# Up weights made in half-channel units two column tiles wide, inputs waiting in weight places, and denominators inverted from a seed

## The diff under test

- An up unit was one hidden tile of 128 by all 512 channels. It is now two hidden tiles by half of the channels, so its LoRA product is two matmuls of 256 columns where it was four of 128. Units come in the order up, up, down, down. The host lays out the quantised weights and scales accordingly.
- Token tiles of pairs 1 and 2 for the first statistics, pair 1 by channels, and LoRA columns wait in places of weights that are written late (up_hi, up_lo, dn_hi) and not in x_odd and x_even. The writers of these weights wait until the places are read.
- For u = 0, 1 and 2 the reciprocal of the denominator on VectorE is replaced by exp(-ln(den)) on ScalarE and one Newton step on VectorE, which gives the negative of the inverse; the residuals subtract. From u = 3 on the reciprocal stays, placed as before.
- Work is moved in program order on all engines for u = 1 and 2. normal for u = 2 is on VectorE alone, the statistics for u = 2 and 3 come early, output(0) is inside the second norm, and TensorE's variance(2) is issued at step 12 of u = 1 and no longer after its last down block.

```diff
+def is_down(n):
+    return n % 4 >= 2
+
+def unit(n):
+    return n // 4 * 2 + n % 2
+
+def up_part(i):
+    return slice(i % 2 * (KT // 2), (i % 2 + 1) * (KT // 2)), slice(i // 2 * 2 * P, (i // 2 + 1) * 2 * P)
...
-        cols_raw = x_even[0:LORA, :, :]
+        cols_raw = up_lo_place[0:LORA, :, HID - CUT:]
+        tokens1 = [dn_hi_place[:, HT - 2 * JT + j, :] for j in ALL]
+        tokens2 = [up_hi_place[:, j, HID - CUT:] for j in ALL]
+        z1 = [dn_hi_place[:, HT - JT + c, :] for c in range(KT)]
...   # SyncE
+            for c in range(KT):
+                load_channels(0, 0, c)
+            load_v(1, SECOND, 0)
             load_weights(6)
             load_weights(7)
-            load_v(1, SECOND, 0)
             load_v(1, SECOND, 1)
+            for j in ALL:
+                load_tokens(1, j, tokens1[j])
             load_weights(8)
             load_weights(9)
-            sp.wait_ge(nt_done, KT)
-            for j in (0, 1):
-                load_tokens(1, j, x_odd[:, j, :])
...
-            sp.wait_ge(bn1_done, JT + 2)
-            for j in (2, 3):
-                load_tokens(1, j, x_odd[:, j - 2, :])
...   # ScalarE
+            def seed(u, js, c):
+                done = KT * u + c
+                place, of = mix[:, c, :], den[:]
...
+                act.wait_ge(den_done, done + 1)
+                nc.scalar.activation(place, of, ACT.Ln).then_inc(log_done, 1)
+                act.wait_ge(log_done, done + 1)
+                nc.scalar.activation(place, place, ACT.Exp, scale=-1.0).then_inc(inv_done, 1)
...   # VectorE
+            def refine(u, js, c):
...
+                dve.wait_ge(inv_done, done + 1)
+                nc.vector.tensor_tensor(of, of, guess, ALU.mult).then_inc(ref_done, 1)
+                dve.wait_ge(ref_done, 2 * done + 1)
+                nc.vector.scalar_tensor_tensor(out=of, in0=of, scalar=-2.0, in1=guess, op0=ALU.add,
+                                               op1=ALU.mult).then_inc(ref_done, 1)
...   # VectorE, the order in the loop of u = 0
             prepare_up(3)
-            numerator(1, SECOND, 1)
+            stats1(2, ALL, tokens1[:2], range(0, 2))
             prepare_dn(3)
-            stats1(2, ALL, [x_odd[:, j, :] for j in (0, 1)], range(0, 2))
-            denominator(1, SECOND, 2)
+            stats1(2, ALL, tokens1[2:], range(2, 4))
             prepare_up(4)
...
-            stats1(2, ALL, [x_odd[:, j, :] for j in (0, 1)], range(2, 4))
...
+            prepare_up(11)
+            normal1(1, bc_of(1))
+            prepare_dn(11)
+            denominator(2, ALL, 0)
...   # TensorE, a weight unit
-                if n % 2 == 0:
-                    for k in range(KT):
-                        last = nc.tensor.matmul(bank[:, k * P:(k + 1) * P], rows[:, 0, k * P:(k + 1) * P], col,
-                                                start=False, stop=(k == KT - 1), skip_group_check=True)
+                if not is_down(n):
+                    ks, _ = up_part(i)
+                    a = i // 2 % 2 * 2 * P
+                    for k in (ks.start, ks.start + 1):
+                        part = slice(k % 2 * 2 * P, (k % 2 + 1) * 2 * P)
+                        last = nc.tensor.matmul(bank[:, part], rows[:, 0, k * P:(k + 1) * P], cols[:, q, a:a + 2 * P],
+                                                start=False, stop=(k % 2 == 1), skip_group_check=True)
...   # TensorE, up(u, js, i) and down(u, js, i)
                 if js == FIRST:
-                    pe.wait_ge(wlo_done, 2 * i + 1)
+                    pe.wait_ge(wlo_done, i // 2 * 4 + 2)
...
-                    pe.wait_ge(wlo_done, 2 * i + 2)
+                    pe.wait_ge(wlo_done, i // 2 * 4 + i % 2 + 3)
...   # TensorE, the loop of u = 1
-                if i == 13:
+                if i == 9:
                     pe.wait_ge(ones_done, 1)
                     mean(2)
+                if i == 12:
+                    variance(2)
             down(1, SECOND, HT - 2)
             down(1, SECOND, HT - 1)
-            variance(2)
```

More of the change, by code:

```diff
@@ L108, in sem @@
             return ctx.enter_context(nc.semaphore(name))
+        with ExitStack() as before:
+            up_hi_place = before.enter_context(nc.sbuf_tensor("up_hi_place", [P, KT, HID], F32))
+            up_lo_place = before.enter_context(nc.sbuf_tensor("up_lo_place", [P, KT, HID], F32))
+            dn_hi_place = before.enter_context(nc.sbuf_tensor("dn_hi_place", [P, HT, D], F32))
         up_hi = sb("up_hi", [P, KT, HID], F32R)
@@ L288, in build @@
         weight_bank = [y1[0], y1[1]] + [acc[2], acc[3]] * (HT - 1)
-        n_bank = [y1[0], turn[0], turn[1], y1[1]]
+        n_bank = [y1[0], acc[0], acc[1], y1[1]]
         block = ctx.enter_context(nc.Block())
@@ L379, in _ @@
             load_v(1, SECOND, 2)
-            for n in range(10, 14):
+            for n in range(10, 12):
+                load_weights(n)
+            for c in range(KT):
+                load_z(1, c, z1[c])
+            for n in range(12, 15):
                 load_weights(n)
             load_v(1, SECOND, 3)
-            for n in range(14, 18):
+            for n in range(15, 18):
                 load_weights(n)
-            sp.wait_ge(bn1_done, JT + 2)
-            for j in (2, 3):
-                load_tokens(1, j, x_odd[:, j - 2, :])
@@ L388, in _ @@
-            for n in range(18, 22):
+            sp.wait_ge(bn1_done, 2 * JT)
+            for j in ALL:
+                load_tokens(2, j, tokens2[j])
+            for n in range(18, 20):
                 load_weights(n)
[L390 to L394, removed]
+            sp.wait_ge(nt_done, KT)
             spread(1, bc_of(1))
-            for n in range(26, 2 * HT):
+            for n in range(20, 26):
@@ L397, in _ @@
                 load_weights(n)
             load_v(2, ALL, 0)
+            for n in range(26, 28):
+                load_weights(n)
             load_v(2, ALL, 1)
[L400 to L403, removed]
+            for n in range(28, 2 * HT):
+                load_weights(n)
             sp.wait_ge(nt_done, 2 * KT)
-            for j in (0, 1):
-                load_tokens(2, j, x_odd[:, j + 2, :])
@@ L407, in _ @@
[L407 to L411, removed]
+            for c in (2, 3):
+                load_channels(1, 1, c)
+            sp.wait_ge(z1_done, KT)
             for c in (0, 1):
-                load_channels(1, 1, c)
-            sp.wait_ge(bn1_done, 3 * JT)
-            for c in (2, 3):
                 load_channels(1, 1, c)
@@ L617, in weight_centre @@
             def weight_centre(n):
-                i = n // 2
-                raw = (wq_dn if n % 2 else wq_up)[:, i % 2, :]
-                act.wait_ge((qdn_in if n % 2 else qup_in)[i % 2], 16 * (i // 2 + 1))
+                i = unit(n)
+                raw = (wq_dn if is_down(n) else wq_up)[:, i % 2, :]
+                act.wait_ge((qdn_in if is_down(n) else qup_in)[i % 2], 16 * (i // 2 + 1))
                 nc.scalar.activation(raw, raw.bitcast(I32), ACT.Copy, bias=-ZERO).then_inc(centred, 1)
             def weight_hi(n):
-                i = n // 2
+                i = unit(n)
                 act.wait_ge(wt_done, n + 1)
-                if n % 2 == 0:
-                    nc.scalar.activation(up_hi[:, :, i * P:(i + 1) * P],
-                                         weight_bank[n][:].rearrange("p (k h) -> p k h", h=P),
+                if is_down(n) and i == HT - 2 * JT:
+                    act.wait_ge(bn1_done, 2 * JT)
+                if not is_down(n) and i == HT - CUTS:
+                    act.wait_ge(bn1_done, 3 * JT)
+                if is_down(n) and i >= HT - JT:
+                    act.wait_ge(z1_done, i - (HT - JT) + 1)
+                if not is_down(n):
+                    ks, hs = up_part(i)
+                    nc.scalar.activation(up_hi[:, ks, hs], weight_bank[n][:].rearrange("p (k h) -> p k h", k=KT // 2),
                                          ACT.Copy).then_inc(whi_done, 1)
@@ L646, in exp_c @@
                 w = u - 2
-                if c < 2:
-                    act.wait_ge(zd_done, 2 * w + c + 1)
-                else:
-                    act.wait_ge(zp_done, 2 * w + c - 1)
+                if first:
+                    act.wait_ge(z1_done, c + 1)
+                elif c < 2:
+                    act.wait_ge(zd_done, 2 * (w - 1) + c + 1)
+                else:
+                    act.wait_ge(zp_done, 2 * (w - 1) + c - 1)
+                if c >= 2:
                     act.wait_ge(den_done, KT * u + c - 1)
-                if first:
+                elif first:
                     act.wait_ge(nlo_done, 2 * KT)
@@ L755, in _ @@
             exp_k(3)
+            weight_hi(3)
+            weight_centre(5)
+            exp_scaled(1, SECOND, 0)
+            cols_split(1)
+            for k in range(KT):
+                norm_hi(0, FIRST, k, n_bank[k])
+            kv_scaled(1, SECOND, 0)
+            exp_scaled(1, SECOND, 1)
+            seed(1, SECOND, 0)
             act.wait_ge(bias_up_in, 16)
@@ L786, in _ @@
```

(134 more changed lines are left out.)

230 lines of the change are left out of this document (136 added, 94 removed).

## What the kernel has to compute

```python
def _wkv(time_decay, time_first, k, v):
    w = -jnp.exp(time_decay)
    u = time_first
    ...
    def step(carry, kv_t):
        aa, bb, pp = carry
        kt, vt = kv_t
        ...
        y_t = (e1 * aa + e2 * vt) / (e1 * bb + e2)
        ...
def _L0_ffn_ref(x1, ...):
    w_up = dequant4bit(w_up_q, w_up_scale).T          # (q - 7.5) * scale, blocks of 64
    y1 = x1 @ w_up + b_up + x1 @ w_up_lora_a @ w_up_lora_b
    x2 = jax.nn.relu(y1)
    w_down = dequant4bit(w_down_q, w_down_scale).T
    y2 = x2 @ w_down + b_down + x2 @ w_down_lora_a @ w_down_lora_b
    return y2
x = x + _L0_xattn_ref(16, 256, 512, ..., _layernorm(x, axis=-1), ctx_2048)
x = x + _L0_ffn_ref(_layernorm(x, axis=-1), ...)
```

## The kernel as it stood

| | us |
|---|---|
| median of 3 runs | 824.01 (823.31 to 824.31) |
| the profiled execution | 823.98 |
| its span in the trace | 822.2 |
| TensorE busy | 769.4 (94%) |
| VectorE busy | 556.4 (68%) |
| ScalarE busy | 323.2 (39%) |
| GpSimd busy | 326.5 (40%) |

### Profiler output for the unedited kernel

One profiled execution on the slowest core, in us unless ns is written; L12 is line 12 of the kernel. 1 busy time (PEld: TensorE's weight loads), 2 busy tenths in 40 slices (PEclk: granted clock), 3 DMA queues, 4 the chain that ended last, 5 costly groups with the idle time before them and its releaser, 6 DMA issues.

```text
span 822.2 us, 10838 instructions
## 1 busy us (share of the span) xinstructions
PE 769.4 (94%) x3740; PEld 638.2 (78%) x3740; DVE 556.4 (68%) x726; ACT 323.2 (39%) x560; POOL 326.5 (40%) x297
## 2 busy tenths in 40 slices
PE   2398979969999999999999999999999999999998
PEld 2387968967888888888888888888888888888886
DVE  7889549967894599658884799469974799430001
ACT  3276643444424433434334433434343432431221
POOL 5356836513542174225442364217432453212221
PEclk9999989998999999999999999999999999999999
DMA  7245543005300511013300530032200500010001
GB/s 237 66 132 150 150 153 87 18 1 180 103 0 1 169 61 51 0 51 127 102 0 0 179 102 0 0 123 93 65 0 2 189 13 0 0 52 0 1 1 51
DMA packets 34605, 55.72 MB, mean 68 GB/s; under 512 B 8112, under 2 KB 9136, under 8 KB 34576
## 3 DMA queue, kind: packets, MB, share of 16 engines
q1 hardware_dynamic: 34576, 55.37, 21.5%
HBM read 46.94 MB, written 8.42 MB: 67 GB/s over the span
## 4 chain that ended last, share of the span: by engine, by line
PE 81%; DVE 12%; issue 3%; POOL 2%; DMA 1%; ACT 1%; SPq 0%; DVEq 0%; POOLq 0%; ACTq 0%
PE y L1276 13%; PE y L1278 13%; PE acc L1294 13%; PE y L1279 13%; PE acc L1296 13%; PE acc L1295 13%; DVE past L922 3%; DVE den L948 2%; DVE den L942 1%; DVE kv L935 1%; PE acc L1221 1%; DVE st L908 1%; DMA x_odd<-in_x 1%; DVE mix L959 1%; DVE up_lo L885 0%
## 5 line engine op out<-in xcount | busy, mean ns | idle before, releaser
L522 POOL TENSOR_TENSOR h_lo<-relu,h_hi 128x512 fp32r<-128x512 f32 (+1 forms) x137 | 174.6, 1276 | 378.0 <-ACT relu L723 352.6
L1276 PE MATMUL y<-n_hi,up_hi 128*128 128x512 f32 (+1 forms) x576 | 215.0, 373 | 8.8 <-DVE n_lo L1057 6.7
L717 ACT ACTIVATE h_hi<-y,bias_up 128x512 fp32r<-128x512 f32 (+1 forms) x144 | 92.1, 639 | 324.4 <-PE y L1279 322.9
L1294 PE MATMUL acc<-h_hi,dn_hi 128*128 128x512 f32 (+1 forms) x576 | 214.0, 372 | 0.3 <-POOL h_lo L522 0.3
L1278 PE MATMUL y<-n_lo,up_hi 128*128 128x512 f32 (+1 forms) x576 | 214.1, 372 | 0.0
L1279 PE MATMUL y<-n_hi,up_lo 128*128 128x512 f32 (+1 forms) x576 | 214.1, 372 | 0.0
L1296 PE MATMUL acc<-h_lo,dn_hi 128*128 128x512 f32 (+1 forms) x576 | 212.5, 369 | 0.0
L1295 PE MATMUL acc<-h_hi,dn_lo 128*128 128x512 f32 (+1 forms) x576 | 212.4, 369 | 0.0
L1276 PEld LDWEIGHTS y<-n_hi,up_hi 128*128 128x128 f32 x576 | 109.2, 190 | 30.3 <-DVE n_lo L1057 7.1
L1278 PEld LDWEIGHTS y<-n_lo,up_hi 128*128 128x128 f32 x576 | 109.2, 190 | 21.0
L1279 PEld LDWEIGHTS y<-n_hi,up_lo 128*128 128x128 f32 x576 | 109.2, 190 | 20.9
(11 more groups left out here) (136 smaller groups left out, 707.6 us busy)
## 6 DMA issues: line engine op xcount, KB each, us to landing
vin<-in_ctx_t SPq DMA_DIRECT2D x28, 256.0 KB, 4.8
mix<-in_x_t SPq DMA_DIRECT2D x28, 256.0 KB, 3.4
x_odd<-in_x SPq DMA_DIRECT2D x20, 256.0 KB, 4.0
wq_up<-in_q_up SPq DMA_DIRECT2D x16, 256.0 KB, 2.8
wq_dn<-in_q_dn SPq DMA_DIRECT2D x16, 256.0 KB, 2.8
x_even<-in_x_t SPq DMA_DIRECT2D x16, 256.0 KB, 3.5
x_odd<-in_x_t SPq DMA_DIRECT2D x16, 256.0 KB, 3.3
out<-x_even SPq DMA_DIRECT2D x16, 256.0 KB, 5.2
```

What stands on the lines that cost most here:

```text
L522: nc.gpsimd.tensor_tensor(h_lo[s][:, part], relu[:, relu_columns(js, i)], h_hi[s][:, part].bitcast(F32), ALU.subtract).then_inc(hlo_done, 1)
L717: nc.scalar.activation(h_hi[s][:, part], y1[i % 2][:, cols], ACT.Relu, bias=bias_up[:, i:i + 1]).then_inc(hhi_done, 1)
L1276: nc.tensor.matmul(y1[i % 2][:, cols], up_hi[:, k, cut], n_hi[:, k, cols], start=(k == 0), stop=False)
L1294: nc.tensor.matmul(bank, dn_hi[:, i, cut], hi, start=begins, stop=False, skip_group_check=js != ALL)
```

## On the chip

About level: a run takes 0.35% less time than it did.

| | before | after |
|---|---|---|
| median, 7 runs each | 823.9 us (823.2 to 824.6) | 821.19 us (819.0 to 822.01) |
| ratio | | 0.9965 (95% interval 0.9953 to 0.9976) |
| the profiled execution / its span | 823.98 / 822.2 us | 821.58 / 819.6 us |
| TensorE busy | 769.4 us | 767.4 us |
| VectorE busy | 556.4 us | 554.3 us |

The kernel is 0.35% faster, about 2.7 us, where 21 us were forecast. The rows of the table that tell most are the last two. The loop of u = 0 became 5.7 us longer (85.0 us before, 90.6 us after) and that of u = 1 became 5.7 us shorter (60.1 and 54.4 us), so the ramp that the change reworks ends where it did.

A forecast was written before the change was run, and what follows sets the result against it. TensorE was taken to bound the kernel, with an interrupted ramp before about 190 us. Terms 6.3 + 6 + 3 + 1.5 + 3 + 2 = 22 us, less about 1 taken back, gave 803 us, 796 to 813.

The forecast's parts named there:

- the two stops of TensorE that it was expected to remove: TensorE's waits of 6.3 us behind the late token tile and 6.7 us at the ramp's end; 6.3 and 6 counted.
- The late token tile: Ramp: VectorE waits 8.1 us for a pair 1 token tile, stopping TensorE; loading it early wins 6.3 us.
- The stop ahead of pair 1's first up block: Ramp's end: TensorE waits 6.7 us for pair 1's first n_lo; VectorE's chain starting earlier wins 6 us.
- The LoRA product: TensorE, 16 up units: two matmuls instead of four save at most 3.8 us, of which 3 counted.
- The start: The 40 us before the first up block: short operations replacing VectorE's reciprocals win about 1.5 us.
- Of the other 9 us of idle in the ramp I expect 3 back: Ramp: of TensorE's 9 us of idle besides the two large waits, 3 us were expected back.
- The clock: Ramp: TensorE's clock no longer falls to 0.95 and 0.83 around the two stops, worth 2 us.
- ScalarE's new seeds and coarser weight units take back about 1: Ramp: a cost of about 1 us, set against the 22 us of expected savings.
- TensorE's slices "all read 9": Profile page from about 190 us on: slices all read 9, and the change does not touch the work there.

## Review

### Why the prediction was wrong

The forecast was 803 us (796 to 813) and the kernel took 821.19 us. The direction was right; the size was off by a factor of eight.

**The main cause.** The change removed the two stops of TensorE that it was expected to remove, and its new order of the queues made waits that add up to as much. TensorE stood 4.1 us for y, 3.4 us for the normed x and 2.3 us for n_lo, all of u = 1 (the second sequence; u = 0 is the first, u = 2 the next pair), ahead of their transposes in steps 7, 9 and 10 of the loop over the 16 hidden tiles of u = 0, while the work behind them in its program did not need them. Its clock fell around the first and behind the last of these stops. With the transposes of y moved back by a step and those of n by half a step, and nothing else, the kernel took 813.2 us and not 821.2. That is 8 of the 18 us that were missing; for the other 10 us no run shows the cause.

**What the small gain is made of.** In the profiled pair of executions the kernel after is 2.6 us shorter. From 41 to 190 us TensorE was idle 22.0 us before and after. It was busy at half the clock for 8.4 us before (around 111.6 to 118.4 and 183.3 to 190.1 us) and for 8.4 us after (81.8 to 88.6 and 105.7 to 109.1 us). What is left is work: TensorE is busy 767.4 us with 3708 matmuls where it was 769.4 us with 3740, and the 32 are those that the LoRA products of 16 up units lost. Where the gain shows in time is luck of the clock's place: the second dip no longer lies on the first up block of u = 2, and from that block on the kernel takes 634.6 us where it took 636.9.

**Step by step.**
- *The late token tile, 6.3 us.* Held: VectorE no longer waits for a load there, and TensorE's stop behind it is gone.
- *The stop ahead of pair 1's first up block, 6 of 6.7 us.* Held: TensorE waits for nothing there, its clock is 1.00 from 180 to 200 us where it was 0.83, and the loop of u = 1 takes 54.4 us where it took 60.1.
- *The LoRA product, 3 us.* Held in kind, a little too large. At the full clock the product of one up unit takes TensorE 0.32 us from its first matmul to the next instruction's, where it took 0.48 us, so 16 units save 2.6 us. With the old units put back alone, which changes their order and the waits on them too, the median rises by 1.5 us.
- *The start, 1.5 us.* Missed. The first up block starts at 39.95 us instead of 40.19, and that lies within the scatter of 39.55 to 40.56 us among kernels with the same start. Newton's two steps take 0.85 us of VectorE where the reciprocal took 1.75, but three of the four numerators behind them take 1.15 us instead of 0.48, since each falls together with a GpSimd operation. Over the ramp up to 190 us the inversions do take 12.0 us less of VectorE (15.4 us for 27.4), as forecast, but the numerators take 4.5 us more (12.2 us for 7.7).
- *"Of the other 9 us of idle in the ramp I expect 3 back".* This is the step that failed. The other idle time did not shrink from 9 to 6 us; it grew to 22 us, by as much as the two stops had been: 9.8 us for the three transposes, and 7.9 us instead of 2.3 us for scaled weight units. With that, 15 of the 18 missing us are idle time. The prediction counted what the trace of before charged to each wait, put new waits at nothing, and did not follow the new order through the four queues. The whole diff shows the order: the first transposes of n moved from the end of step 8 to the middle of step 9 and the last ones from step 9 to step 10, while the second norm that feeds them moved in VectorE's program from step 7 to step 8. That norm took VectorE from 91.12 to 97.31 us; TensorE had work until 93.96 us. In the kernel before it ran from 83.44 to 88.40 us, and TensorE waited 0.6 us for it. The forecast did not lay the one against the other.
- *The clock, 2 us.* Missed. The two dips of before went and two others came: the mean clock is 0.83 from 80 to 100 us and 0.91 from 100 to 120 us.
- *"ScalarE's new seeds and coarser weight units take back about 1".* Neither is the main cause. With the reciprocal put back alone the kernel takes 825.9 us, 4.7 us more: the seeds cost 3.9 us in the loop of u = 0, and win 6.8 us in that of u = 1, where with the reciprocal TensorE stops for the low parts of h, 4.3 us the longest. With the old weight units put back the waits for scaled units hardly change (4.4 us for 5.1 from 45 to 80 us).
- *TensorE's slices "all read 9" from about 190 us on.* All but the last, which reads 8 in both kernels; nothing hangs on it.

**What the experiments add.** The load of weight unit 20 stood behind a 4.0 us wait for the write of the layernorm row. Putting two loads ahead of it won 2.5 us, because the transposes of y stood behind that unit; with the transposes moved as well the kernel takes 812.7 us, not measurably less than the 813.2 us without. These are one fault seen from two sides. Of TensorE's 15.9 us of idle time at 813 us, 10.0 us are waits for scaled weight units; with the reciprocal back such waits were 5.5 us instead of 7.9, so the seeds on ScalarE are likely a part of them, which was not tried at 813 us. The next bound after the transposes is the second norm of u = 1. The three kernels with the later transposes all reach step 10 of the loop at 93 us, even the one in which GpSimd takes its residual sums later and TensorE gets to step 7 at 73.8 us and not 76.5, since VectorE waits for a two-column rstd behind GpSimd's weight scaling. That this is the bound is read from the chain of waits; it was not taken away in a run.

### What to carry to other kernels

When a change reorders several in-order queues, a wait removed is worth its time only if the new order puts no other wait in its place (here 13.0 us of stops went and TensorE was idle for 22.0 us as before): for each item moved, lay the time from its producer's start to its end against the work that its consumer has between, and do it first for the engine that bounds. Put what only hands on to a later stage (transposes for the next unit, small statistics) behind all work of the current one that is ready, and loads that have a deadline ahead of a round trip that has none. A wait of 4 us on the bounding engine can cost more than it reads: here the clock fell during it and stayed down for 5 us of work. And two dips of the clock that go are no gain where two others come; add up the busy time at the lower clock in both kernels.

### What the runs showed of the hardware

**A VectorE operation with two inputs in SBUF waited for a GpSimd operation under way.** The four numerators of u = 0 (128x256, inputs kv and past) took 1.15, 1.15, 1.15 and 0.48 us after, and 0.48 us each before. The third and the fourth, VectorE in the kernel after:

```profile
25.43 1.15 DVE L1060 SCALAR_TENSOR_TENSOR mix<-kv,beta,past 128x256 f32<-128x256 f32 x1
...
30.84 0.48 DVE L1060 SCALAR_TENSOR_TENSOR mix<-kv,beta,past 128x256 f32<-128x256 f32 x1
```

and GpSimd, which is idle at 30.84 us:

```profile
25.14 1.15 POOL L562 TENSOR_TENSOR wq_dn<-wq_dn,scales 128x512 f32<-128x512 f32 x1 [0.75 <-ACT wq_dn L653]
26.65 0.72 POOL L527 TENSOR_TENSOR mix<-mix,den 128x256 f32<-128x256 f32 x1 [0.36 <-DVE mix L1060]
```

The scaling ends at 26.29 us, the numerator 0.29 us later. The reciprocal does not show this: in the kernel before the eight of this width took 1.75 us on average, the first of them (13.26 to 15.01 us) with a whole GpSimd scaling of 1.04 us inside it. With the reciprocal put back alone all four numerators took 0.48 us again. So replacing a long one-input operation by short two-input ones moved the work under GpSimd's. The Trainium skill, "SBUF — State Buffer", section "Who interferes with whom", states the same: a VectorE instruction with two SBUF inputs contends with a GpSimd instruction that reads SBUF, since the port pair they share is held by one of them exclusively and the order of issue decides who blocks, and one with a single SBUF input outside the 2-port modes does not contend. The trace agrees with both halves: 1.15 us against 0.48 us for the numerators, 1.75 us for the reciprocal with and without.

**The clock can fall with a stop of a few microseconds, and need not.** Granted clock in the kernel after, in stretches of 5 us around the stop from 79.5 to 83.6 us:

```profile
80.00:85.00 5.00, 1.41 (x7) 1.41 (x8) 1.28 (x3) 0.63 (x1) 2.41 (x3) 0.68 0.33 118
85.00:90.00 5.00, 5.00 (x30) 4.90 (x29) 0.69 (x1) 1.96 (x5) 1.04 (x1) 0.64 0.21 56
90.00:95.00 5.00, 3.96 (x34) 3.65 (x32) 3.90 (x8) 3.79 (x8) 3.48 (x5) 1.00 0.52 141
```

TensorE was busy in every moment from 85 to 90 us and did 30 matmuls, where 42 to 45 fill such a stretch at the full clock of 2.4 GHz; for most of it the clock was at 1.2 GHz. It had fallen at 81.8 us, with TensorE idle since 79.5 us, and rose at 88.6 us, with TensorE busy again since 83.6 us. The 1.8 us that a clock of 0.64 loses in these 5 us come on top of the stop of 4.1 us. The gap of 3.4 us ahead of 97.4 us shows no such dip (1.00 from 95 to 100 us), the one of 2.3 us ahead of 104.5 us does (0.66 from 105 to 110 us). One and the same wait of 1.9 us in the loop of u = 1 was followed by no dip in the kernel after (ahead of 154.9 us, then 1.00 from 155 to 160 us) and by one with the later transposes (ahead of 146.1 us, 0.72 from 145 to 150 us). The length of a stop alone does not tell.

**Two fp32r matmuls of 256 columns cost less than four of 128.** At the full clock the LoRA product of an up unit takes 0.48 us in two, and took 0.64 us in four, from the first start to the last end; to the start of the next instruction it takes 0.32 and took 0.48 us.
